# Cross-attention: products with v and the sums of exponents in one pass over the exponents, the halves of a strip exchanged on VectorE

## The chip, the cores and the metric

The kernel runs on one core of one Trainium2 chip. The time is that of the device, in microseconds (us), for one execution of the whole program. The trace names the engines PE (TensorE; PEld its weight loads), DVE (VectorE), ACT (ScalarE), POOL (GpSimd) and SP (SyncE, which issues the transfers).

## The reference

One decoder layer on x of 64 sequences x 128 tokens x 256 channels: a gated recurrence with output gate, a cross-attention on ctx (also 64 x 128 x 256), and a quantized feed-forward part, each followed by a residual and a normalization. The change concerns the cross-attention:

```python
Q, K, V = proj(query, Wq, bq), proj(key, Wk, bk), proj(value, Wv, bv)   # 16 heads of 16 channels
scores = jnp.einsum('bhqd,bhkd->bhqk', Q, K) / SCALE
attn = jax.nn.softmax(scores, axis=-1)
out = jnp.einsum('bhqk,bhkd->bhqd', attn, V)
out = out.transpose(0, 2, 1, 3).reshape(B, S, D)
return out @ Wo.T + bo
```

All arithmetic here is float32.

## The kernel before

Three blocks run one after the other: `recurrence_block`, `attention_block`, `feedforward_block`. `attention_block` covers about 755 to 1532 us of the profiled execution. It takes two sequences (a pair) per step, 32 pairs, and its steps are a software pipeline written out by hand: each engine has a function `step(p, ...)`, and its instructions run in exactly the order of that function; engines wait for each other by counting semaphores. In step p, `front` is the first half of the work for pair p (turn x, finish the recurrence's output `on`, gate, product with w_out, x1), `attn` the attention for pair p-1 (its two sequences are n0 = 2p-2 and n0+1), and `tail` the end of the attention for the second sequence of pair p-2 (n0-1).

For a sequence n, TensorE makes the scores of 16 heads in four banks (`scores`), VectorE takes the maxima (`maxima`, whose end is m_ready), TensorE turns them (L912) and makes the scores again less the maximum (`probs`), and ScalarE writes the exponents (`exps`). A strip is 32 rows of the bank `att_a` (BA), for two heads. `values` fills it: first L932, with weights `ones_half`, for the sums of exponents in the columns DEN, then L938 for the products with v in the columns NUM. Each head's v (16 columns) stands in `v_half` beside 16 zeros, so that two heads add into the two halves of one strip. `inverse` on ScalarE makes 1/sum as exp(-ln(sum)), `att` on VectorE multiplies, `att_out` on TensorE is the product with Wo, and `residual` on VectorE adds x1b (x1 + bo). All of values, att_out and residual use the one bank `att_a`.

On SyncE the loads of a pair (att_x, att_ctx, att_o; att_o is what the recurrence left) wait for x1_ready of an earlier step. `stats_o` on VectorE is the first to read att_o. In the rows, numbers at the end of names are left out: `att_x` as output of L1176 is x1, written by `apply`; `att_res` as output of L1144 is the residual behind att_out; `st_o` is stats_o.

## Time and profile before

| | us |
|---|---|
| median of 3 runs | 2122.64 (2120.15 to 2123.76) |
| the profiled execution, its own time | 2120.45 |
| its span | 2118.7 |
| PE busy | 1970.2 (93%) |
| DVE busy | 1558.1 (74%) |
| ACT busy | 1265.3 (60%) |
| POOL busy | 316.3 (15%) |

The span is that of the instructions in the trace, the time that of the whole execution. Busy shares are averages over three blocks with different limits.

### The profile page before, as it was taken

The page shows a single profiled execution, that of the slowest core. Times are in us where ns is not written, and L with a number is a line of the kernel's source. Part 1 is how long each engine was busy: PE and PEld are TensorE (multiplying, and loading weights), DVE is VectorE, ACT ScalarE, POOL GpSimd, SP SyncE. Part 2 cuts the span into 40 slices and gives each one's busy share as a digit, 9 for nine tenths or more (in the row PEclk, how much of TensorE's full clock was granted, in tenths as well). Part 3 has the DMA queues.
Part 4 walks back from the last instruction along what each step waited for, and adds up shares of the span by engine and source line. Part 5 has one row for each costly group of instructions (what it writes and reads, how often), then busy time and mean ns, then how long its engine had stood idle before and what let it go on. Part 6 is the DMA issues. An engine that isn't in the chain of part 4 may idle for free. (4 is left out here: it accounts for less than half of the span.)

```text
span 2118.7 us, 72804 instructions
## 1 busy us (share of the span) xinstructions
PE 1970.2 (93%) x29431; PEld 1348.3 (64%) x29431; DVE 1558.1 (74%) x2810; ACT 1265.3 (60%) x2047; POOL 316.3 (15%) x324
## 2 busy tenths in 40 slices
PE   7999999999999879999999999999799988799798
PEld 4666666666666667777777777777555433344687
DVE  6777767777777757677767767776545599998887
ACT  4454454454455346766776676667477666688564
POOL 1111211210100111111111111111000033200011
PEclk9999999999999889999999999999899999999999
DMA  4010010010110011100110011000034588689574
GB/s 120 23 33 23 24 32 23 25 31 23 28 28 23 18 51 32 45 30 30 31 44 30 30 42 33 30 30 30 2 149 178 208 312 311 238 337 424 196 263 156
DMA packets 87528, 196.81 MB, mean 93 GB/s; under 512 B 11059, under 2 KB 64566, under 8 KB 87350
## 3 DMA queue, kind: packets, MB, share of 16 engines
q1 hardware_dynamic: 87350, 194.03, 25.8%
q8 instruction: 161, 2.64, 0.5%
q14 instruction: 17, 0.14, 0.0%
HBM read 108.01 MB, written 85.98 MB: 92 GB/s over the span
## 5 line engine op out<-in xcount | busy, mean ns | idle before, releaser
L1349 PE MATMUL ff_twin<-ff_xq,w_uh 128*128 (+1 forms) x1152 | 346.6, 383 | 31.0 <-DVE ff_top L1732 26.5
L1349 PEld LDWEIGHTS ff_twin<-ff_xq,w_uh 128*128 128x128 f16 x1152 | 110.2, 98 | 176.5 <-issue 34.3
L1349 PE MATMUL ff_twin<-ff_xq,w_ul 128*128 (+1 forms) x576 | 219.8, 382 | 0.0
L545 ACT ACTIVATE x<-rec_e,rec_hidden 128x512 f32<-128x512 f32 x256 | 155.8, 701 | 35.5 <-PE rec_e L380 35.5
L1127 DVE TENSOR_REDUCE mneg<-att_s 128x4 f32<-128x512 f32 x256 | 158.9, 682 | 19.3 <-PE att_s L902 18.5
L661 DVE TENSOR_TENSOR x<-rec_x,rec_until 128x512 f32<-128x512 f32 x256 | 158.6, 680 | 17.9 <-PE rec_x L364 17.9
L392 PE MATMUL rec_x<-x 32*32 32x64 f32 x8192 | 146.7, 218 | 17.3 <-DVE x L661 10.4
L392 PEld LDWEIGHTS rec_x<-x 32*32 32x32 f32 x8192 | 125.6, 107 | 53.5 <-issue 53.2
L1030 ACT ACTIVATE att_e<-att_s 128x512 f32<-128x512 f32 x256 | 132.2, 604 | 37.2 <-PE att_s L922 37.2
L349 PE MATMUL rec_f<-rec_xT,w_rec 128*128 128x256 f32 x512 | 136.6, 400 | 0.9 <-ACT rec_v L527 0.9
L341 PE MATMUL rec_f<-w_rec,rec_xT 128*128 128x512 f32 x256 | 128.6, 625 | 6.2 <-DVEq L594 5.1
L697 DVE TENSOR_TENSOR rec_tmp<-rec_x,x 32x256 f32<-32x256 f32 (+1 forms) x192 | 80.8, 421 | 66.2 <-PE rec_x L420 48.5
L1249 POOL TENSOR_TENSOR rs<-mv,half_pow 128x1 f32<-128x1 f32 (+1 forms) x96 | 57.8, 602 | 477.7 <-DVE mv L1171 378.5
L691 DVE TENSOR_TENSOR rec_tmp<-rec_x,x 128x512 f32<-128x512 f32 x128 | 83.8, 682 | 58.6 <-PE rec_x L392 58.6
L288 POOL TENSOR_TENSOR rec_o<-rec_tmp 128x512 f32<-128x512 f32 x32 | 41.1, 1284 | 572.8 <-DVE rec_tmp L714 572.8
L1793 DVE TENSOR_TENSOR ff_out<-ff_whole,s_other 128x1536 f32<-128x1536 int16 x64 | 113.0, 1770 | 17.5 <-ACT s_other L1536 13.3
L349 PEld LDWEIGHTS rec_f<-rec_xT,w_rec 128*128 128x128 f32 x512 | 90.0, 190 | 33.0 <-ACT rec_v L527 11.2
L1797 DVE TENSOR_REDUCE ff_topg<-ff_out 128x1536 f32 (+1 forms) x64 | 110.0, 1741 | 0.2 <-DVE ff_coef L1780 0.2
L545 ACT ACTIVATE x<-rec_e 128x512 f32<-128x512 f32 x64 | 38.1, 597 | 119.2 <-PE rec_e L380 119.2
L1742 DVE TENSOR_REDUCE ff_top<-ff_out 128x1536 f32 (+1 forms) x32 | 56.1, 1754 | 69.9 <-ACT ff_out L1482 69.9
L684 DVE TENSOR_TENSOR x<-x,rec_v 128x2048 f32<-128x2048 f32 x32 | 73.4, 2292 | 43.1 <-ACT x L545 43.1
L1349 PEld LDWEIGHTS ff_twin<-ff_xq,w_ul 128*128 128x128 f16 x576 | 56.8, 99 | 67.9 <-issue 2.1
(251 smaller groups left out, 4429.8 us busy)
## 6 DMA issues: line engine op xcount, KB each, us to landing
raw_scratch<-ff_out SPq DMA_DIRECT2D x32, 768.0 KB, 3.2
ff_in<-raw_scratch SPq DMA_DIRECT2D x32, 768.0 KB, 5.9
gate_scratch<-ff_out SPq DMA_DIRECT2D x28, 768.0 KB, 3.6
ff_in<-gate_scratch SPq DMA_DIRECT2D x28, 768.0 KB, 9.8
product_scratch<-ff_out SPq DMA_DIRECT2D x28, 768.0 KB, 9.4
ff_out<-product_scratch SPq DMA_DIRECT2D x28, 768.0 KB, 6.1
att_x<-in_x SPq DMA_DIRECT2D x32, 256.0 KB, 2.7
att_ctx<-in_ctx SPq DMA_DIRECT2D x32, 256.0 KB, 2.9
```

Source lines behind the costliest of these rows:

```text
L341: T.matmul(bank_[:], xT[:, kc, b * P:(b + 1) * P], wr[:, kc, 2:4].rearrange("p a d -> p (a d)"), start=(kc == 0), stop=False)
L349: m = T.matmul(bank_[:, oc * 2 * P:(oc + 1) * 2 * P], wr[:, kc, i, oc * P:(oc + 1) * P], xT[:, kc], start=(kc == 0), stop=(kc == KC - 1))
L392: m = T.matmul(X[k][rows(c), h * NR * HD:(h + 1) * NR * HD].rearrange("p (r i) -> p r i", r=NR), mt[rows(c), b, hd, rows(c)], e[rows(c), s ...
L545: A.activation(out, E[(s + k) % 2][:], ACT.Exp, bias=hidden[:, asks, r:r + 1] if r < NR else 0.0, scale=-1.0 if asks else 1.0).then_inc(q[ ...
L661: V.tensor_tensor(mt[:, b].rearrange("p (a j m) n -> p j a m n", a=KC, m=2)[:, j], X[j].rearrange("p (a m n) -> p a m n", a=KC, m=2), unti ...
L691: V.tensor_tensor(tmp[:, k * HH:(k + 1) * HH, 0:NR], X[k].rearrange("p (h r i) -> p h r i", r=NR, i=HD), um[:, s, :, k * HH * HD:(k + 1) * ...
L697: V.tensor_tensor(tmp[lanes, b * H:(b + 1) * H, k], bank_[lanes, b * D:(b + 1) * D].rearrange("p (h i) -> p h i", i=HD), e[lanes, s, k, b ...
L1030: A.activation(e[:, b, j], X[j][:], ACT.Exp).then_inc(q["e_ready"], 1)
L1127: V.tensor_reduce(mneg[:, 4 * j:4 * j + 4], X[j].rearrange("p (h k) -> p h k", h=4), AX.X, ALU.max, negate=True).then_inc(q["s_taken"], 1)
L1349: m = T.matmul(bank_[:], weights(wp, kc, a, c), tile[:, xp, kc], start=(i == 0), stop=(i == len(terms) - 1))
L1793: V.tensor_tensor(ob[:, u, s], whole[:, u, s], other[:, s], ALU.mult).then_inc(q["prod"], 1)
L1797: V.tensor_reduce(topg[:, bass.ds(2 * k + s, 1)], ob[:, u, s], AX.X, ALU.max, apply_absolute_value=True).then_inc(q["maxed"], 1)
```

## The change

`v_half` is set to 1 instead of 0 ahead of the attention, so the 16 columns beside each head's v hold ones. One product per head then gives a strip of which one half holds the product with v and the other the sum of exponents, and the products with `ones_half` are gone. Heads of even place have the product in the first half of the strip and those of odd place in the second; each has 128 columns of its own. To divide, ScalarE takes the logarithm of both sets of columns (`logs`), with scale and bias of 1 and 0 in the half that holds the sum and 0 and 1 in the other, so that the other half gives ln 1 = 0; GpSimd adds the two (`both`); ScalarE takes exp(-x) (`inverse`); VectorE gathers the two products into one set of columns (`merge`), exchanges the halves of each strip of the inverses (`stream_shuffle` in `att`), and multiplies. The order of the steps changes on TensorE, ScalarE and VectorE, and one of the two table loads ahead of the logarithms is gone.

```diff
-                G.memset(t["v_half"][:], 0.0).then_inc(qw["cleared"], 1)
+                G.memset(t["v_half"][:], 1.0).then_inc(qw["cleared"], 1)
...
-        ld = sb("att_ld", [P, KC * P])
-        rc = sb("att_rc", [P, KC * P])
+        ld = sb("att_ld", [P, 2, KC, P])
+        rc = ld[:, 1].rearrange("p o q -> p (o q)")
+        sw = sb("att_swapped", [P, KC, P])
...
-        NUM, DEN = BA[:, 0:KC * P], BA[:, KC * P:]
-        own = sb("own", [P, HH])
+        VO = BA.rearrange("p (o k q) -> p k o q", o=KC, k=2)
+        CROSS = [HD + i for i in range(HD)] + list(range(HD))
+        own = th[:, 0:HH]
...
                 def values(n, s, b):
                     wait_if(pe, q["res2_ready"], n)
                     pe.wait_ge(q["e_ready"], NR * n + NR)
-                    for k in range(2):
+                    for c in range(4):
                         for j in range(NR):
-                            T.matmul(DEN[rows(j)].rearrange("p (o q) -> p o q", o=KC), t["ones_half"][:, k],
-                                         e[:, b, j].rearrange("p (o m q) -> p m o q", o=KC, m=2)[:, k],
-                                         start=(k == 0), stop=False, skip_group_check=True)
-                    for oc in range(KC):
-                        for k in range(2):
-                            for j in range(NR):
-                                m = T.matmul(NUM[rows(j), oc * P:(oc + 1) * P],
-                                             t["v_half"][:, s, b, 4 * oc + j, k * 2 * HD:(k + 1) * 2 * HD],
-                                             e[:, b, j, (2 * oc + k) * P:(2 * oc + k + 1) * P],
-                                             start=False, stop=(k == 1), skip_group_check=True)
+                            m = T.matmul(BA[rows(j), c * P:(c + 1) * P],
+                                         t["v_half"][:, s, b, 4 * (c // 2) + j, c % 2 * 2 * HD:(c % 2 + 1) * 2 * HD],
+                                         e[:, b, j, c * P:(c + 1) * P], start=True, stop=True)
                     m.then_inc(q["pv_made"], 1)
...
+                    if front:
                         pe.wait_ge(q["on_ready"], 2 * p + 2)
                         wait_if(pe, q["res1_ready"], p)
                         turn4(F[2], on, q["onT_made"])
                     if tail:
-                        values(n0 - 1, s, 1)
+                        att_out(n0 - 2)
                     if attn:
                         pe.wait_ge(q["x1_ready"], 2 * p)
                         if front:
                             pe.wait_ge(q["xT_ready"], p + 1)
                         turn4(F[0], x1, q["x1T_made"])
+                    if tail:
+                        values(n0 - 1, s, 1)
...
                     if attn:
                         probs(n0 + 1, so, 1)
-                        att_out(n0)
...
+                def logs(n):
+
+                    act.wait_ge(q["pv_made"], n + 1)
+                    wait_if(act, q["crossed"], n)
+                    for k in range(2):
+                        A.activation(ld[:, k], VO[:, k], ACT.Ln, bias=t["part"][:, k:k + 1],
+                                     scale=t["part"][:, 1 - k:2 - k]).then_inc(q["ld_ready"], 1)
+
                 def inverse(n):
-                    A.preload_act_table_set("natural_log_exp_and_others")
-                    act.wait_ge(q["pv_made"], n + 1)
-                    wait_if(act, q["rc_ready"], n)
-                    A.activation(ld[:], DEN, ACT.Ln).then_inc(q["ld_ready"], 1)
-                    act.wait_ge(q["ld_ready"], n + 1)
-                    wait_if(act, q["att_ready"], n)
-                    A.activation(rc[:], ld[:], ACT.Exp, scale=-1.0).then_inc(q["rc_ready"], 1)
+
+                    act.wait_ge(q["ls_ready"], n + 1)
+                    A.activation(rc, ld[:, 0].rearrange("p o q -> p (o q)"), ACT.Exp, scale=-1.0).then_inc(q["rc_ready"], 1)
...
-                    if tail:
-                        inverse(n0 - 1)
                     if attn:
                         act.wait_ge(q["x1T_made"], p)
                         A.activation(flat(x1T), F[0][:], ACT.Copy).then_inc(q["x1T_ready"], 1)
+                    if tail:
+                        logs(n0 - 1)
+                        inverse(n0 - 1)
...
                     if attn:
                         shift_out(n0, 0)
                         exps(n0, 0)
-                        inverse(n0)
+                        A.preload_act_table_set("natural_log_exp_and_others")
+                        logs(n0)
                     if front and has_next(p):
                         context(p + 1)
                     if attn:
                         shift_out(n0 + 1, 1)
+                        inverse(n0)
                         exps(n0 + 1, 1)
...
+                def merge(n):
+
+                    dve.wait_ge(q["ld_ready"], 2 * n + 2)
+                    dve.sem_inc(q["seen"], 1)
+                    V.copy_predicated(VO[:, 0], t["part"][:, 1:2].bitcast(mybir.dt.int32).unsqueeze(2).to_broadcast([P, KC, P]),
+                                      VO[:, 1]).then_inc(q["merged"], 1)
+
                 def att(n):
+
                     dve.wait_ge(q["rc_ready"], n + 1)
-                    V.tensor_tensor(attT.rearrange("p k n -> p (k n)"), NUM, rc[:], ALU.mult).then_inc(q["att_ready"], 1)
+                    wait_if(dve, q["att_ready"], n)
+                    dve.sem_inc(q["seen"], 1)
+                    V.stream_shuffle(sw.rearrange("p o q -> p (o q)"), rc, CROSS).then_inc(q["crossed"], 1)
+                    dve.wait_ge(q["merged"], n + 1)
+                    dve.wait_ge(q["crossed"], n + 1)
+                    V.tensor_tensor(attT[:], VO[:, 0], sw[:], ALU.mult).then_inc(q["att_ready"], 1)
...
                     if tail:
+                        merge(n0 - 1)
                         att(n0 - 1)
...
                     if attn:
                         maxima(n0 + 1)
-                        att(n0)
+                        merge(n0)
                     if front:
                         dve.wait_ge(q["res1_ready"], p + 1)
                         stats(res1, st_1, mv_1, q["var_1"], q["c_stats_1"], p)
                     if attn:
-                        residual(n0, so, 0, p - 1)
+                        att(n0)
                     if front:
                         wait_if(dve, q["x1b_ready"], p)
                         apply(res1, mv_1, rs_1, q["rstd_1"], x1, q["x1_ready"], p)
                     if attn:
+                        residual(n0, so, 0, p - 1)
                         stats2(n0, 0)
                         apply2(n0, 0)
...
+                def both(n):
+
+                    pool.wait_ge(q["ld_ready"], 2 * n + 2)
+                    G.tensor_tensor(ld[:, 0], ld[:, 0], ld[:, 1], ALU.add).then_inc(q["ls_ready"], 1)
+
                 def step(p, s, before, front, attn, tail):
                     n0 = 2 * p - 2
+                    if tail:
+                        both(n0 - 1)
                     if front and has_next(p):
                         power(q["var_o"], p + 2, mv_o[:, :, 1], rs_o[:], q["rstd_o"])
                     if tail:
                         power(q["var_2"], n0, mv_2[:, 1, 1:2], rs_2[:, 1:2], q["rstd_2"])
+                    if attn:
+                        both(n0)
```

The rows below are instructions in program order, of the first of the two steps that a pass of the loop holds (VectorE's is its end and the start of the next step). The first place is TensorE, from the turn of `on` to the products for k. Before:

```order
L867 MATMUL att_f<-ident,att_on 128x128 [waits a_res1_ready,a_on_ready]
L867 MATMUL att_f<-ident,att_on 128x128 x3
L69 REGISTER_ALU
L929 ISA [waits a_res2_ready]
L932 MATMUL att_a<-att_e,ones_half 32x256 [waits a_e_ready]
L932 MATMUL att_a<-att_e,ones_half 32x256 x7
L938 MATMUL att_a<-att_e,v_half 32x128 x16
L974 REGISTER_ALU [waits a_x1_ready]
L867 MATMUL att_f<-ident,att_x 128x128 [waits a_xT_ready]
L867 MATMUL att_f<-ident,att_x 128x128 x3
L875 MATMUL att_f<-att_cT,w_x 128x256 [waits a_cT_ready]
```

and now:

```order
L869 MATMUL att_f<-ident,att_on 128x128 [waits a_res1_ready,a_on_ready]
L869 MATMUL att_f<-ident,att_on 128x128 x3
L940 REGISTER_ALU
L942 MATMUL att_a<-w_x,att_attT 128x256 [waits a_att_ready]
L942 MATMUL att_a<-w_x,att_attT 128x256
L970 REGISTER_ALU [waits a_x1_ready]
L869 MATMUL att_f<-ident,att_x 128x128 [waits a_xT_ready]
L869 MATMUL att_f<-ident,att_x 128x128 x3
L931 ISA [waits a_res2_ready]
L934 MATMUL att_a<-att_e,v_half 32x128 [waits a_e_ready]
L934 MATMUL att_a<-att_e,v_half 32x128 x15
L877 MATMUL att_f<-att_cT,w_x 128x256 [waits a_cT_ready]
```

The att_out of the previous step's first sequence (L942) now stands here, and the products with v (L934) have moved behind the turn of x1.

The second place is ScalarE, from the scaling of `on` (att_ogb) to the queries (att_qm). Before:

```order
L1055 ACTIVATE att_ogb<-att_f,beta,gamma 128x256 [waits a_y_ready]
L1055 ACTIVATE att_ogb<-att_f,beta,gamma 128x256
L1033 ACT_TABLE_LOAD
L1034 ISA
L69 REGISTER_ALU [waits a_pv_made]
L1036 ACTIVATE att_ld<-att_a 128x256 [waits a_rc_ready]
L1039 ACTIVATE att_rc<-att_ld 128x256 [waits a_att_ready,a_ld_ready]
L1061 ACTIVATE att_x1T<-att_f 128x512 [waits a_x1T_made]
L1065 ACTIVATE att_kT<-att_f,bk 128x256 [waits a_k_made]
L1065 ACTIVATE att_kT<-att_f,bk 128x256
L1069 REGISTER_ALU
```

and now:

```order
L1056 ACTIVATE att_ogb<-att_f,beta,gamma 128x256 [waits a_y_ready]
L1056 ACTIVATE att_ogb<-att_f,beta,gamma 128x256
L1060 ACTIVATE att_x1T<-att_f 128x512 [waits a_x1T_made]
L1031 ISA
L69 REGISTER_ALU [waits a_pv_made]
L1034 ACTIVATE att_ld<-att_a,part 128x256 [waits a_crossed]
L1034 ACTIVATE att_ld<-att_a,part 128x256
L1040 ACTIVATE att_ld<-att_ld 128x256 [waits a_ls_ready]
L1067 ACTIVATE att_kT<-att_f,bk 128x256 [waits a_k_made]
L1067 ACTIVATE att_kT<-att_f,bk 128x256
L1071 REGISTER_ALU
```

The table load is gone, x1T is copied ahead of the logarithms, and the exponential (L1040) waits for GpSimd's sum, with kT behind it.

The third place is VectorE, from the largest values of x2 (x_top) to the statistics of att_o. Before:

```order
L1161 REGISTER_ALU [waits a_x2_ready]
L1161 TENSOR_REDUCE x_top<-x 128x1
L1136 REGISTER_ALU
L1137 TENSOR_TENSOR att_attT<-att_a,att_rc 128x256 [waits a_rc_ready]
L69 REGISTER_ALU [waits a_loaded1]
L1166 BN_STATS st_o<-att_o 128x6 [waits a_on_ready]
```

and now:

```order
L1175 REGISTER_ALU [waits a_x2_ready]
L1175 TENSOR_REDUCE x_top<-x 128x1
L1138 ISA
L1140 COPY_PREDICATED att_a<-part,att_a 128x2x128 [waits a_ld_ready]
L1145 REGISTER_ALU
L1148 STREAM_SHUFFLE att_swapped<-att_ld 128x256 [waits a_rc_ready,a_att_ready]
L1151 TENSOR_TENSOR att_attT<-att_a,att_swapped 128x256 [waits a_crossed,a_merged]
L69 REGISTER_ALU [waits a_loaded1]
L1180 BN_STATS st_o<-att_o 128x6 [waits a_on_ready]
```

One instruction behind one wait has become three behind three waits, the last for the shuffle's own result.

## Rows read from the trace of the kernel before

**Rows 1.** Stretches: busy of PE, PEld, DVE, ACT, POOL; PE clock; transfer share; GB/s.
```profile
800.00:1500.00 700.00, 687.34 (x8692) 518.11 (x8689) 497.06 (x1345) 478.72 (x870) 111.66 (x149) 1.00 0.10 33
1510.00:1514.00 4.00, 3.51 (x30) 2.04 (x29) 1.59 (x5) 0.75 (x2) 0.00 (x0) 0.50 0.02 4
```

**Rows 2.** By tile: ns min/median/max, first and last start.
```profile
L1262 POOL TENSOR_TENSOR att_x1b<-att_x,bo x32: 1272/1280/1290, 778.0 to 1500.4; 128x512 f32<-128x512 f32 x32
```

**Rows 3.** Waits from 800 to 1500 us: total, times, longest.
```profile
DVE st_o L1166 <- DMA att_o<-rec_scratch: 29.9, 29, 1.7
...
PEld att_f L912 <- DVE mparts L1133: 17.6, 53, 0.3
```

**Rows 4.** In order of time, 1099 to 1110 us: start, duration, engine, line, operation.
```profile
1100.84 0.22 DVE L1133 TENSOR_TENSOR mparts<-mneg,mparts 128x64 bf16<-128x64 f32 x1
1100.99 0.41 DVE L1137 TENSOR_TENSOR att_attT<-att_a,att_rc 128x256 f32<-128x256 f32 x1
...
1102.29 1.13 PE L947 MATMUL att_a<-w_x,att_attT 128*128 128x256 f32 x4
...
1102.38 2.07 ACT L1030 ACTIVATE att_e<-att_s 128x512 f32<-128x512 f32 x4 [0.57 <-PE att_s L922]
1102.61 0.17 DVE L1171 TENSOR_SCALAR mv<-mv 128x2 f32<-128x2 f32 x1
...
1103.26 0.60 PE L867 MATMUL att_f<-ident,att_x 128*128 128x128 f32 x4
1103.46 0.42 DVE L1144 TENSOR_TENSOR att_res<-att_a,att_x1b 128x256 f32<-128x256 f32 x1 [0.68 <-PE att_a L947]
...
1103.80 0.72 DVE L1176 TENSOR_SCALAR att_x<-att_res,mv,rs 128x256 f32<-128x256 f32 x2
1104.30 0.63 ACT L1049 ACTIVATE att_xT<-att_f 128x512 f32<-128x512 f32 x1
...
1104.50 1.07 PE L932 MATMUL att_a<-att_e,ones_half 128*32 128x256 f32 x16 [0.20 <-ACT att_e L1030]
...
1105.38 1.06 PE L938 MATMUL att_a<-att_e,v_half 128*32 128x128 f32 x32
...
1105.85 1.28 ACT L1033 ACT_TABLE_LOAD   x1
...
1106.37 0.66 PE L867 MATMUL att_f<-ident,att_x 128*128 128x128 f32 x4
...
1106.86 1.89 PE L875 MATMUL att_f<-att_cT,w_x 128*128 128x256 f32 x8
...
1107.14 0.38 ACT L1036 ACTIVATE att_ld<-att_a 128x256 f32<-128x256 f32 x1
1107.56 0.42 ACT L1039 ACTIVATE att_rc<-att_ld 128x256 f32<-128x256 f32 x1
...
1108.01 0.42 DVE L1137 TENSOR_TENSOR att_attT<-att_a,att_rc 128x256 f32<-128x256 f32 x1 [0.49 <-ACT att_rc L1039]
...
1109.64 0.75 DVE L1166 BATCH_NORM_STATS2 st_o<-att_o 128x6 f32<-128x256 f32 x2 [1.21 <-DMA att_o<-rec_scratch]
```

**Rows 5.** In order of time, the second maxima of the same step.
```profile
1117.77 0.69 DVE L1210 TENSOR_TENSOR att_yT<-att_silu,att_ogb 128x512 f32<-128x512 f32 x1 [0.19 <-DVE att_silu L1206]
...
1124.38 0.23 DVE L1133 TENSOR_TENSOR mparts<-mneg,mparts 128x64 bf16<-128x64 f32 x1
...
1124.80 0.23 PE L912 MATMUL att_f<-ident_b,mparts 128*128 128x128 bf16 x1
```

**Rows 6.** In order of time, ScalarE's pair with two tiles, and the residual.
```profile
1110.85 1.02 ACT L1071 ACTIVATE att_qm<-att_f,bq_half,half 128x256 f32<-128x256 f32 x2 [0.15 <-PE att_f L882]
...
1112.46 0.42 DVE L1144 TENSOR_TENSOR att_res<-att_a,att_x1b 128x256 f32<-128x256 f32 x1
```

**Rows 7.** GpSimd's groups by form: busy us, mean ns, idle before.
```profile
L1262 POOL TENSOR_TENSOR att_x1b<-att_x,bo 128x512 f32<-128x512 f32 x32 | 41.0, 1282 | 34.8 <-DVE att_x L1176 34.8
...
L1249 POOL TENSOR_TENSOR rs<-mv,half_pow 128x1 f32<-128x1 f32 x64 | 35.5, 555 | 99.2 <-DVE mv L1153 99.2
```

More of the change, by code:

```diff
@@ L816, in attention_block @@
             k_made k_ready on_ready onT_made ogb_ready y_ready v_made v_ready wout_made res1_ready x1_ready x1b_ready
-            s_made s_taken m_ready mt_made mt_ready t_made e_ready pv_made ld_ready rc_ready
+            s_made s_taken m_ready mt_made mt_ready t_made e_ready pv_made ld_ready ls_ready rc_ready merged crossed seen
             att_ready wo_made res2_ready x2_ready var_o rstd_o var_1 rstd_1 var_2 rstd_2
@@ L1098, in constants @@
                     ident = t["ident"]
-                    c.did(V.tensor_reduce(own[:], ident.rearrange("p (v d) -> p v d", v=HH), AX.X, ALU.add))
+                    c.did(V.tensor_reduce(own, ident.rearrange("p (v d) -> p v d", v=HH), AX.X, ALU.add))
                     c.did(V.tensor_reduce(t["pick"][:], ident.rearrange("p (g h) -> p h g", h=H), AX.X, ALU.add))
-                    c.did(V.memset(t["ones_half"][:], 0.0))
                     c.wait()
-                    c.did(V.tensor_reduce(t["half"][:], own.rearrange("p (j m) -> p m j", m=2), AX.X, ALU.add))
-                    for m in range(2):
-                        c.did(V.memset(t["ones_half"][:, m, m * HD:(m + 1) * HD], 1.0))
+                    c.did(V.tensor_reduce(t["part"][:], own.rearrange("p (j m) -> p m j", m=2), AX.X, ALU.add))
                     c.did(V.tensor_scalar(t["gamma"][:], t["gamma"][:], 0.5, None, ALU.mult))
@@ L1108, in constants @@
                     c.wait()
-                    c.did(V.tensor_scalar(t["half"][:], t["half"][:], 1.0 / HD ** 0.5, None, ALU.mult))
+                    c.did(V.tensor_scalar(t["half"][:], t["part"][:], 1.0 / HD ** 0.5, None, ALU.mult))
                     c.did(V.tensor_copy(t["ident_b"][:], ident[:]))
@@ L1951, in decoder_layer @@
             t.update({
-                "half": se("half", [P, 2]), "bq_half": se("bq_half", [P, 2, KC]), "ones_half": se("ones_half", [P, 2, 2 * HD]),
+                "half": se("half", [P, 2]), "bq_half": se("bq_half", [P, 2, KC]), "part": se("part", [P, 2]),
                 "mparts": se("mparts", [P, P // H, H], BF16), "pick": se("pick", [P, H]), "pick_b": se("pick_b", [P, H, P], BF16),
```

## The prediction

> **What bounds the kernel now.** The diff touches only the attention part, so I read that stretch alone. First the sums over 800 to 1500 us [rows 1]: TensorE is busy 687.3 of 700 us, idle 0.42 a step, at a granted clock of 1.00, VectorE 497.1, ScalarE 478.7, GpSimd 111.7. Taken alone this says that TensorE is the bound and that every product removed is time won. The row of the pair's last GpSimd product [rows 2] gives the period: 32 pairs start between 778.0 and 1500.4, so 23.30 us each.
>
> Then the waits [rows 3], because a share of 98% does not exclude a second loop of the same length. VectorE waits at stats_o for the landing of att_o in all 29 steps of the stretch, 29.9 us in all or 1.03 each; TensorE's transpose of the maxima (L912) waits for VectorE's mparts 53 times of 60. A loop that runs through VectorE and a transfer should then be visible in one step in order of time, and it is [rows 4, 5]. Call M the end of the second maxima, 1100.84 + 0.22 = 1101.06. From there: TensorE transposes, adds the maxima back, and makes att_out from 1102.29; the residual starts when it lands, 1103.46; x1 is written from 1103.80 to 1104.52 (L1176); this lets SyncE issue the loads of the pair after next, and att_o lands for stats_o at 1109.64. From 1109.64 VectorE has no idle time of weight until its next maxima; yT (L1210) lets TensorE make the product with w_out and the second scores, these the second maxima, and the next M is 1124.38 + 0.23 = 1124.61 [rows 5]. So stats_o to M is 14.97 us, and M to stats_o is 8.58 here; this step's transfer wait is 1.21 and the mean is 1.03, so 8.40 is typical. 8.40 + 14.97 = 23.37, the whole period. **The loop over VectorE and the transfer is closed with no slack; TensorE is only nearly as long.**
>
> **What the removed products are worth.** The sums of exponents (L932) start at 1104.50 and the products with v (L938) at 1105.38 [rows 4]: 0.88 us per call, 64 calls, 56.3 us of TensorE. One call stands between the second scores and the second maxima's transpose. That transpose starts at 1124.80, 0.19 after M [rows 5], and has to wait for it with or without the 0.88. The other stands ahead of the turn of x1, from where TensorE has slack up to the first maxima, which VectorE starts only when its own work behind stats_o is done. Both are off the loop: I cost the removal at 0 as long as the loop over VectorE holds; without that cover it is the 56.3 us.
>
> **What is added.** The exponents' sums now lie in the same bank as the products, so four things replace one logarithm and one product: two logarithms with scale and bias from tiles, an addition on GpSimd, a copy_predicated and a stream_shuffle on VectorE. On VectorE, `merge` takes the old place of the product behind the second maxima and by the nearest row, a 128x256 operation on att_a (L1137), costs the same 0.42, so var_1 is ready as before at 1102.61 + 0.17 = 1102.78. Then `att` stands ahead of the writing of x1: shuffle 0.42, a wait for its own result (0.19, as ahead of yT [rows 5]), product 0.42, end 1103.81; x1 starts 0.07 before that recorded end, as unheld VectorE instructions do (L1133 to L1137), at 1103.74 against 1103.80 before. The x1 and transfer part of the loop keeps its length, the residual having moved behind x1.
>
> The other half of a step is different. TensorE's order is now: turn x, turn on, att_out(n0-2), turn x1, values(n0-1). I follow it on the clock of the shown step [rows 4]:
> - att_ready 1103.81, att_out from 1103.87 (for handovers between engines I take 0.03 to 0.09; rows show 0.03, from L1039's end 1107.98 to 1108.01, and 0.04, from L947's end 1103.42 to 1103.46); the group behind it starts 0.97 later, 1104.84.
> - the turn of x1 also needs xT (L1049), ready 1104.93: it starts 1105.00 and takes 0.49 (1106.37 to 1106.86).
> - values waits for res2_ready: att_out's end 1103.87 + 1.13 = 1105.00, residual to 1105.46. values from 1105.55, 1.06, end 1106.61. Before, it ended at 1106.44.
> - two logarithms: 1.02 for a pair that reads scale and bias from tiles [rows 6], against 0.38 for one with neither (L1036). From 1106.67 to 1107.69. The table load of 1.28 us ahead of the old pair is gone, but it ended at 1107.13, only 0.7 us after the products, so it saves little here.
> - GpSimd's addition, 128x256: not in the trace. Bounds: half of the 128x512 row's 1.28, 0.64, and the whole of it, 1.28 [rows 7]; the straight line from the 128x1 row's 0.56 gives 0.92. I take 0.80, between the half and the line. 1107.77 to 1108.57.
> - exponential 0.42 (L1039), 1108.63 to 1109.05; shuffle 1109.08 to 1109.50; own wait 0.19; product 0.42, end 1110.11; stats_o can start at 1110.08.
>
> Before, att was done at 1108.01 + 0.42 = 1108.43 and VectorE then waited for the transfer until 1109.64. That idle time is the cover of the new chain, and it is too short: M to stats_o becomes 1110.08 - 1101.06 = 9.02 against 8.40, **+0.62 us a step**. What is late next: behind att(n0-1) on VectorE stand stats_o, apply_o, the residual, and the first maxima, without idle time to absorb it, so M moves by as much. On ScalarE kT moves behind the exponential and with it the second query; kT, a pair much like the one of 1.02, ends near 1110.0, query and att_out(n0-1) take 1 us each, 1112.0; the residual behind it started at 1112.46 [rows 6] and is now 0.4 later: covered. ScalarE's exponential of the even half goes between mT and the exponents, where ScalarE was idle for 0.57 (L1030): room for 0.42, covered.
>
> Sum: 29 steps have stats_o behind att, 29 x 0.62 = 18.0. In the drain, where nothing follows to hide it, two chains at the end each gain 0.64 of logarithms, 0.94 of an addition with its handovers, 0.61 of a shuffle with its wait, and lose 0.88 of products: 1.3 each, of which I take 0.2 as hidden, 2.4 together. 2120.45 + 18.0 + 2.4 = 2140.9 against the profiled execution's own time; the median of the three runs lies 2.2 above that execution, so 2143.
>
> [...] The 128x512 row shows 2.5 ns a column [rows 7]. [...]
>
> **The ends of the unknown costs.** Low: addition 0.64 (-0.16), shuffle as one of L1176's pair of 0.72, 0.36 (-0.12 for two), logarithms 2 x 0.38 as if scale and bias were free (-0.26): +0.08 a step, 2122.6 + 2.3 + 2.4 = 2127. High: addition 1.28 (+0.48), each shuffle as an operation of twice the columns, L1210's 0.69 (+0.54): +1.64 a step, 47.6 us, 2173. copy_predicated has the same two ends, but at att it lies in VectorE's idle time ahead of the shuffle, and at the second maxima an excess of 0.27 would delay x1 and then att_out: another 0.27 a step at most, 8 us. I take 0.42 for both, the price of the row that moves as many columns of the same bank. All ends at once is unlikely; I keep 2127 to 2160 as this case's own range.
>
> **Rivals.**
> - *TensorE is the bound after all* (the other side). If the loop over VectorE has slack that the waits hide, each period gives back up to 2 x 0.88: 2122.6 - 56 = 2066, less if only one call counts (2094). For it: 98% busy. Against: the m_ready waits and the transfer wait in all 29 steps. It decides if M to M without TensorE's removed work came out below 23.1 us. 9%.
> - *The chain fits under the transfer*: the pieces cost their low ends, or TensorE reaches values earlier because x and on are turned before. Then the loop is x1's, -0.06 x 29 = -1.7, plus 2.4: 2123. 16%.
> - *The clock falls.* TensorE would be busy 22.9 - 1.8 = 21.1 of 23.9 us, 88%, in gaps below 1 us. In the drain, where TensorE already waits more, the clock was 0.50, the 1.2 GHz level, from 1510 to 1514 us [rows 1]. A step at that level needs about 42 us of TensorE; three of 30 such steps cost 3 x 18 = 54: about 2195. Against it: no step is likely to hold a gap over 1 us. The Trainium skill, TensorE: Matmul & The Clock Gate, "A second HAM failure mode", tells of short idle times between groups that make the clock swing; by that rule this case would come true, while the rows at 98% busy cannot show it. 5%.
>
> **How the numbers follow.** The forecast has 70%, the rivals 9, 16 and 5. A measurement of this kernel tells 0.2%, 4.2 us, from no change. Slower: 68 of the 70, and 5, and 1 of the 16: 0.74. Faster: 9, and 2 of the 16: 0.11. Same: 0.15. The range 2119 to 2160 takes in the forecast's own and the hidden chain; it leaves out the TensorE case, the clock and the forecast's upper tail.
>
> **What would show it.** Period about 23.9 by the x1b row. stats_o no longer released by att_o's transfer but standing directly behind the product of att; GpSimd's addition near 0.8 and the pair of logarithms near 1.0; TensorE idle time up from 0.4 to about 2.8 a step, with the transpose of the maxima still waiting for mparts. If the transfer still releases stats_o in every step, the chain was priced too high, and the time is near 2123; if the transpose waits for nothing and the period is near 22, my reading of the loop was wrong.

## The result and the profile after

The changed kernel takes 2153.6 us (median of 4 runs, 2149.4 to 2156.2) against 2123.1 of the kernel before in the same measurement: a ratio of 1.0144, 95% interval 1.0127 to 1.016. The forecast was slower, 2143 in a range of 2119 to 2160.

The head of the page of the changed kernel, and its windows from 800 to 1500 us (length, busy time and instructions of PE, PEld, DVE, ACT, POOL, granted clock, DMA share, GB/s):

```profile
span 2152.6 us, 71255 instructions
...
PE 1972.4 (92%) x28407; PEld 1338.1 (62%) x28407; DVE 1621.7 (75%) x2999; ACT 1255.3 (58%) x2079; POOL 362.6 (17%) x388
```

```profile
800.00:1500.00 700.00, 664.89 (x7455) 490.77 (x7454) 538.56 (x1474) 452.47 (x868) 151.25 (x203) 1.00 0.10 33
```

TensorE is busy 665 us of 700 where it was busy 687 [rows 1], at the same full clock. Its idle time a step rose from 0.4 to 1.2 us, less than the 2.8 of the forecast; where the rest of the removed work went, the first experiment shows. In a shorter loop a smaller share could mean time won; here the loop is longer. By tile, the pair's last GpSimd product gives the period, and the rows under it the new links of the chain (ns min/median/max, first and last start):

```profile
L1287 POOL TENSOR_TENSOR att_x1b<-att_x,bo x32: 1259/1271/1279, 780.1 to 1527.5; 128x512 f32<-128x512 f32 x32
```

```profile
L1034 ACT ACTIVATE att_ld<-att_a,part x128: 553/560/564, 796.6 to 1556.5; 128x256 f32<-128x256 f32 x128
L1270 POOL TENSOR_TENSOR att_ld<-att_ld x64: 721/722/729, 797.7 to 1557.1; 128x256 f32<-128x256 f32 x64
L1040 ACT ACTIVATE att_ld<-att_ld x64: 407/412/417, 799.2 to 1557.9; 128x256 f32<-128x256 f32 x64
...
L1140 DVE COPY_PREDICATED att_a<-part,att_a x64: 418/428/430, 798.7 to 1557.3; 128x256 f32<-128x256 int32 x64
...
L1148 DVE STREAM_SHUFFLE att_swapped<-att_ld x64: 437/442/456, 800.3 to 1558.5; 128x256 f32<-128x256 f32 x64
L1151 DVE TENSOR_TENSOR att_attT<-att_a,att_swapped x64: 424/425/427, 800.9 to 1559.1; 128x256 f32<-128x256 f32 x64
```

The period is (1527.5 - 780.1) / 31 = 24.11 us against 23.30 [rows 2]. The waits of the changed kernel from 800 to 1500 us (total, times, longest):

```profile
POOL att_ld L1270 <- ACT att_ld L1034: 290.4, 58, 9.2
...
ACT att_ld L1040 <- POOL att_ld L1270: 24.2, 29, 0.8
...
PEld att_f L914 <- DVE mparts L1134: 21.3, 57, 0.5
...
DVE att_swapped L1148 <- ACT att_ld L1040: 18.1, 29, 1.2
...
DVE st_o L1180 <- DMA att_o<-rec_scratch: 0.8, 2, 0.6
```

The wait of 29.9 us for the transfer [rows 3] has become 0.8; in its place VectorE waits for the end of the chain of logarithms, addition and exponential in all 29 steps. In order of time, one step of the changed kernel, from the second maxima of the step before it to its own:

```profile
1089.61 0.22 DVE L1134 TENSOR_TENSOR mparts<-mneg,mparts 128x64 bf16<-128x64 f32 x1
...
1093.61 0.66 PE L869 MATMUL att_f<-ident,att_x 128*128 128x128 f32 x4
...
1094.29 1.08 PE L934 MATMUL att_a<-att_e,v_half 128*32 128x128 f32 x32
...
1095.52 1.02 ACT L1034 ACTIVATE att_ld<-att_a,part 128x256 f32<-128x256 f32 x2 [0.57 <-PE att_a L934]
...
1096.61 0.72 POOL L1270 TENSOR_TENSOR att_ld<-att_ld 128x256 f32<-128x256 f32 x1 [0.84 <-ACT att_ld L1034]
...
1097.37 0.42 ACT L1040 ACTIVATE att_ld<-att_ld 128x256 f32<-128x256 f32 x1 [0.83 <-POOL att_ld L1270]
...
1097.99 0.44 DVE L1148 STREAM_SHUFFLE att_swapped<-att_ld 128x256 f32<-128x256 f32 x1
...
1098.54 0.42 DVE L1151 TENSOR_TENSOR att_attT<-att_a,att_swapped 128x256 f32<-128x256 f32 x1
...
1098.88 0.74 DVE L1180 BATCH_NORM_STATS2 st_o<-att_o 128x6 f32<-128x256 f32 x2
...
1112.91 0.72 POOL L1270 TENSOR_TENSOR att_ld<-att_ld 128x256 f32<-128x256 f32 x1 [9.19 <-ACT att_ld L1034]
1113.27 0.41 DVE L1132 CAST mparts<-mneg 128x64 bf16<-128x64 f32 x1
...
1113.72 0.22 DVE L1134 TENSOR_TENSOR mparts<-mneg,mparts 128x64 bf16<-128x64 f32 x1
```

Read it from one M (the end of the second maxima) to the next. This step's M ends at 1113.72 + 0.22 = 1113.94, the one before it a period earlier, at 1089.61 + 0.22 = 1089.83. From there to stats_o are 1098.88 - 1089.83 = 9.05 us, and from stats_o to M 15.06. This step is one of the shorter ones: over the 29 steps of the stretch the means are 9.15 and 15.05, against 8.40 and 14.93 before (24.20 together; the first and last periods of the block are shorter, so the period over all is 24.11). The last three rows show what the forecast did not have: the cast of the second maxima, 0.20 elsewhere, takes 0.41, while GpSimd's addition for the other sequence runs (1112.91 to 1113.63).

The 33.9 us by which the span grew (2152.6 - 2118.7) lie as follows. Start of the attention, first x1b at 780.1 instead of 778.0: 2.1; in the experiments below, which leave all ahead of the attention alone, this start lies anywhere from 778.1 to 784.5, so one execution of each kernel cannot put the 2.1 down to the change. 31 periods: 747.4 - 722.4 = 25.0. The drain, from the last x1b to the first large product of the feed-forward part: 1527.5 to 1573.9 against 1500.4 to 1541.4, 46.4 - 41.0 = 5.4. The rest of the feed-forward part: 1.4.

### The profile page after: what moved, and what is told of

Its sections match the earlier page's. It is cut to its first block and busy times, and to the rows that moved or that the text cites. A ratio compares the mean times of both kernels' runs of the same rounds, so it can differ in the third digit from the quotient of the medians.

```text
span 2152.6 us, 71255 instructions
## 1 busy us (share of the span) xinstructions
PE 1972.4 (92%) x28407; PEld 1338.1 (62%) x28407; DVE 1621.7 (75%) x2999; ACT 1255.3 (58%) x2079; POOL 362.6 (17%) x388
## 5 line engine op out<-in xcount | busy, mean ns | idle before, releaser
L918 PE MATMUL att_s<-att_qm,att_kT 32*128 32x256 f32 x1024 | 141.8, 433 | 1.0 <-DVE mneg L1128 1.0
L1270 POOL TENSOR_TENSOR att_ld<-att_ld 128x256 f32<-128x256 f32 x64 | 46.3, 723 | 325.0 <-ACT att_ld L1034 325.0
```

Of the source, the lines that this page charges most:

```text
L918: T.matmul(X[j][:, oc * 2 * P:(oc + 1) * 2 * P].rearrange("p (m q) -> p m q", m=2), kT[rows(j), s, oc, toks], qm[rows(j), oc, :, toks], st ...
```

## Experiments

Times are medians, ratios are to the kernel before in the same batch (2122.1, 2122.2 and 2123.4 us), with 95% intervals; the period is always (last - first x1b) / 31 of the profiled execution. The changed kernel was not run again in these batches, so against it compare the ratios (1.0144) and the periods (24.11).

**The kernel before without the products for the sums.** What is their removal alone worth?

```diff
-                    for k in range(2):
-                        for j in range(NR):
-                            T.matmul(DEN[rows(j)]..., t["ones_half"][:, k], ...)
...
-                                             start=False, stop=(k == 1), skip_group_check=True)
+                                             start=(k == 0), stop=(k == 1), skip_group_check=True)
...
-                    A.activation(ld[:], DEN, ACT.Ln)
+                    A.activation(ld[:], NUM, ACT.Exp, scale=0.001)
```

> The kernel before with nothing changed but that the products with ones (L932, 0.88 us a call, 64 calls) are left out; the first activation of the inverse reads the products with v instead (an exponential of the same shape), so the division is by a wrong number. Theory (the loop over VectorE and the transfer of att_o bounds a step): the freed 56 us turn into idle time of TensorE, the period stays at 23.3 us, time 2123 within 6 us. Rival (TensorE is the bound, the loss of the change came from what it added): up to 56 us faster, about 2067.

Measured: 2123.8 us, ratio 1.0007 (0.9994 to 1.002), period 23.40. Its windows row and its transfer wait:

```profile
800.00:1500.00 700.00, 668.33 (x7724) 507.59 (x7725) 495.10 (x1341) 470.16 (x866) 111.49 (x149) 1.00 0.11 33
```

```profile
DVE st_o L1161 <- DMA att_o<-rec_scratch: 32.3, 29, 2.1
```

The time did not move, and VectorE waits for the transfer as before. TensorE's idle time grew from 12.7 to 31.7 us of 700, by 19 us only, though 60 calls of 0.88 us, 53 us, are gone from the stretch. The other 35 us are in the rows of the scores made again (`probs`, L916), of the kernel before and of this one: busy time of PE and PEld from that line alone, then one group of each in order of time.

```profile
800.00:1500.00 700.00, 90.13 (x960) 41.43 (x960) 1.00 0.10 33
```

```profile
800.00:1500.00 700.00, 125.03 (x960) 61.46 (x960) 1.00 0.11 33
```

```profile
1124.00 0.86 PE L916 MATMUL att_s<-att_qm,att_kT 32*128 32x256 f32 x8
```

```profile
1109.71 1.73 PE L916 MATMUL att_s<-att_qm,att_kT 32*128 32x256 f32 x8
```

The 960 instructions are the same and each is as long as before (median 0.426 us), but they are spread out: TensorE reaches them about 0.9 us earlier, and each must wait until VectorE has taken the maxima from its bank. Their recorded lengths bridge those waits, which then count as busy. On an engine that is busy 98% of the stretch, the removed work was worth nothing. The rival by which TensorE is the bound (up to -56 us) is refuted.

**The changed kernel without GpSimd's addition.**

```diff
-                    act.wait_ge(q["ls_ready"], n + 1)
+                    act.wait_ge(q["ld_ready"], 2 * n + 2)
...
-                        both(n0 - 1)
-                        both(n0)
```

> The changed kernel with GpSimd's addition of the two logarithms left out: the exponential reads the first logarithm alone and waits for both, so the half of the rows has a wrong divisor. Theory (the chain from the products with v to the end of att is too long for the cover of the transfer): the chain loses the 0.72 us of the addition and a handover of 0.1, stats_o is released by att_o's landing again, and the cast of the maxima, which takes 0.41 us where it overlaps the addition and 0.20 elsewhere, goes back to 0.20. Period from 24.1 to 23.3 or 23.4 us, time about 2130. Rival (VectorE's added work is the cause): no VectorE instruction goes, time stays near 2154, or 2147 with the cast's part.

Measured: 2131.3 us, ratio 1.0053 (1.0033 to 1.0072), period 23.36, transfer wait 2.2 us in all. With the addition go its 0.72 and its handover from the chain, and the stretching of the cast, and the period is as long as that of the kernel before, though shuffle, merge and the pair of logarithms remain. So 0.75 of the 0.81 us a step, 22 of the 30 us, hang on the addition. One part of the expectation missed: the transfer releases stats_o in 3 steps only, so this chain (8.57 us from M to stats_o on average, 8.40 before) still sets the loop, and that the period is about the old one is no sign that the old loop is back.

**The changed kernel without both copy_predicated.** Is it VectorE's load?

```diff
-                    V.copy_predicated(VO[:, 0], ..., VO[:, 1]).then_inc(q["merged"], 1)
+                    dve.sem_inc(q["merged"], 1)
```

> The changed kernel with both copy_predicated (0.43 us each, two a step) left out: att multiplies the first set of columns alone, which is wrong for half of the heads. Theory: one copy lies in VectorE's idle time ahead of the shuffle, the other ahead of x1, whose turn waits for xT and not for it, so nothing moves, 2154 within 5 us. Rival (VectorE's load is the bound): 0.7 to 0.8 us a step less, about 2130.

Measured: 2153.4 us, ratio 1.0146 (1.0126 to 1.0166), period 24.02. Waits of this kernel, same stretch:

```profile
DVE att_swapped L1147 <- ACT att_ld L1040: 37.7, 29, 1.9
```

VectorE does 17.6 us less in 700 and waits 19.6 us longer for the exponential (18.1 in the changed kernel). The two copies are not what costs the time. The shuffles, 0.44 each, stand in the chain itself, and no run takes them out.

**The kernel before with one addition on GpSimd that nobody reads,** 128x256, once a step, at the place of the even sequence's addition. Does the mere presence of the addition cost anything?

```diff
+                def both(n, p):
+                    pool.wait_ge(q["ld_ready"], n + 1)
...
+                    G.tensor_tensor(idle[:], t["bo"][:], t["bv"][:], ALU.add)...
...
+                    if attn:
+                        both(n0, p)
```

> The kernel before with one useless addition on GpSimd a step (128x256, constants into a tile that nobody reads, released by the logarithm of the even half, where the changed kernel adds). Theory (GpSimd and VectorE get in each other's way): the cast of the second maxima (L1131) takes about 0.41 us instead of 0.20 in the steps, it is on the loop, so the period grows by 0.2 us and the time by 6, to about 2129. Rival (the cast is longer in the changed kernel for another reason): casts stay at 0.20 and the time at 2123.

Measured: 2131.7 us, ratio 1.0051 (1.0034 to 1.0067), period 23.57. In order of time, one step of this kernel, and another one of it:

```profile
1034.55 0.73 POOL L1255 TENSOR_TENSOR att_idle<-bo,bv 128x256 bf16<-128x256 f32 x1 [9.40 <-ACT att_ld L1037]
1034.69 0.64 DVE L1132 CAST mparts<-mneg 128x64 bf16<-128x64 f32 x1
```

```profile
1011.13 0.73 POOL L1255 TENSOR_TENSOR att_idle<-bo,bv 128x256 bf16<-128x256 f32 x1 [9.60 <-ACT att_ld L1037]
1011.30 0.63 DVE L1134 TENSOR_TENSOR mparts<-mneg,mparts 128x64 bf16<-128x64 f32 x1
```

An addition on which nothing waits costs 0.27 us a step. The cast begun inside it, or the tensor_tensor behind the cast, does not end before the addition does (the addition ends at 1035.28 and the cast at 1035.33; 1011.86 and 1011.93 in the other step); both read and write SBUF, and take 0.20 and 0.22 alone. The Trainium skill, SBUF — State Buffer, "Who interferes with whom", has VectorE and GpSimd share one pair of ports: a cast can enter a two-port mode, and then whoever issues first holds the pair for the whole instruction and the other blocks; a tensor_tensor with both inputs in SBUF contends with GpSimd's reads. The trace agrees: behind an addition begun first, 0.64 for 0.20 and 0.63 for 0.22. In which mode the cast runs, no row shows.

**The changed kernel with the even sequence's addition held** until the second maxima are through.

```diff
                     if attn:
+                        pool.wait_ge(q["m_ready"], n0 + 2)
                         both(n0)
```

> The changed kernel, with GpSimd's addition of the even half held back until the maxima of the odd half are done (one wait more on GpSimd). Theory (the addition blocks VectorE's cast while it runs): all casts take 0.20 us, M comes 0.22 earlier, but ScalarE's exponential and with it the exponents start up to 0.1 later; net 0.1 to 0.2 us a step, time 2147 to 2151. Rival (the cast's length has no effect on the step): 2154.

Measured: 2149.2 us, ratio 1.0132 (1.0106 to 1.0159), period 23.93. Casts of the maxima, by tile, in the changed kernel and in this one:

```profile
L1132 DVE CAST mparts<-mneg x64: 194/197/599, 790.5 to 1549.0; 128x64 bf16<-128x64 f32 x64
```

```profile
L1132 DVE CAST mparts<-mneg x64: 194/195/197, 790.9 to 1544.8; 128x64 bf16<-128x64 f32 x64
```

No cast is stretched any more, and the period falls by 0.18 to the 23.9 of the forecast. The time falls by 4.4 us, less than 31 x 0.18 = 5.6: the drain of this execution is 48.4 us (1522.3 to 1570.7). The intervals of the two ratios overlap (1.0127 to 1.016 for the changed kernel), so the gain is shown by the casts and the period and not by the time.

**att_o loaded a step earlier,** with a semaphore of its own, in both kernels. Is the transfer wait of the kernel before on the loop?

```diff
+                def both_loads(pair, slot, last=False):
+                    if not last:
+                        sp.wait_ge(q["on_ready"], 2 * pair)
+                        load_o(pair + 1, 1 - slot)
+                    sp.wait_ge(q["x1_ready"], 2 * (pair - 1))
+                    load(pair, slot)
...
-                    dve.wait_ge(a_loaded[s], 48 * (before + 1))
+                    dve.wait_ge(o_loaded[s], 16 * (before + 1))
```

> The kernel before, with the load of att_o issued a whole step earlier (as soon as apply_o has read its slot) instead of behind x1; x and ctx are loaded as before. Theory (the loop is closed through this transfer): stats_o no longer waits for it (1.03 us a step before), and a step shrinks until TensorE is the bound, 22.9 us of work and some small waits: period 22.9 to 23.2, 4 to 12 us faster, 2110 to 2118. Rival (the transfer's wait is idle time that costs nothing): the wait goes, the time stays at 2122.

> The changed kernel with the same earlier load of att_o and nothing else. Theory: stats_o already waits for att's product and not for the transfer (0.8 us of waiting in 29 steps), so nothing moves, 2154 within 4 us. Rival (the transfer still belongs to the loop of the changed kernel): faster by 10 or more.

Measured: the kernel before falls to 2118.8 us, ratio 0.9984 (0.9974 to 0.9994), period 23.16; the changed one stays at 2152.3, ratio 1.0143 (1.0126 to 1.016), period 24.10. The first has this row:

```profile
800.00:1500.00 700.00, 690.79 (x8749) 522.47 (x8748) 501.56 (x1352) 482.27 (x875) 113.46 (x151) 1.00 0.11 32
```

VectorE no longer waits for the transfer at all, so it did close the loop of the kernel before, but the period falls by 0.14 us only, a little less than expected. With 690.8 of 700 us busy TensorE is the likely next bound; no run takes products out of this kernel, so that is argued. For the changed kernel the transfer no longer matters. The gain of 0.16% is within what I called no change, although its interval leaves out 1.

**stats_o ahead of the attention product on VectorE,** in the kernel before and in the changed one, with att_o loaded early in both; in the changed one GpSimd's power for stats_o goes ahead of the addition as well.

```diff
+                    if front and has_next(p):
+                        stats_o(p + 1, 1 - s, before + s)
                     if tail:
                         merge(n0 - 1)
                         att(n0 - 1)
                     if front and has_next(p):
-                        stats_o(p + 1, 1 - s, before + s)
                         apply_o(p + 1, 1 - s)
```

> The kernel before with the same two edits as the changed kernel in the run on the order (earlier load of att_o, stats_o ahead of att). Theory: VectorE has slack then and TensorE with the sums' products is the bound at 22.9 us and small waits, so no faster than with the earlier load alone, 2110 to 2118, and slower than the changed kernel with the same edits if that reaches under 22.9. Rival (the products with ones cost nothing even then): as fast as that one.

> The changed kernel with the earlier load of att_o, and on VectorE stats_o of the next pair ahead of merge and att of the odd half, and on GpSimd its power ahead of the addition. Theory (a chain of waits, not VectorE's load, sets the step): the statistics, their power and their waits (2.1 us from att's end to apply_o) now lie in the idle time while ScalarE and GpSimd make the inverse; the step shrinks by 1 to 1.5 us until TensorE (21.1 us of work) or the first scores are late: period 22.5 to 23.0, time 2105 to 2120, faster than the kernel before. Rival (VectorE's work is the bound): the same work in another order gives the same time, 2154.

Measured: the kernel before 2118.4 us, ratio 0.9987 (0.9977 to 0.9996), period 23.15, no more than the early load alone; these two are the fastest kernels of the study. The changed kernel 2262.0 us, ratio 1.0665 (1.0647 to 1.0683), period 27.53: my expectation missed by 140 us. Its windows row and a step of it in order of time:

```profile
800.00:1500.00 700.00, 609.12 (x6488) 453.48 (x6487) 475.76 (x1288) 394.00 (x757) 130.66 (x178) 0.93 0.09 28
```

```profile
1111.10 1.02 ACT L1051 ACTIVATE att_ld<-att_a,part 128x256 f32<-128x256 f32 x2 [0.57 <-PE att_a L951]
...
1114.22 0.70 POOL L1283 TENSOR_TENSOR rs_o<-mv_o,half_pow 128x2 f32<-128x2 f32 x1 [2.86 <-DVE mv_o L1202]
...
1114.88 0.72 POOL L1288 TENSOR_TENSOR att_ld<-att_ld 128x256 f32<-128x256 f32 x1
...
1115.64 0.42 ACT L1057 ACTIVATE att_ld<-att_ld 128x256 f32<-128x256 f32 x1 [3.51 <-POOL att_ld L1288]
...
1116.84 2.07 PE L901 MATMUL att_f<-att_x1T,w_x 128*128 128x256 f32 x4 [3.09 <-ACT att_kT L1084]
...
1118.70 1.91 PE L959 MATMUL att_a<-w_x,att_attT 128*128 128x256 f32 x4
```

The logarithms are done at 1112.12, but the addition stands in GpSimd's queue behind a power that waits for stats_o, and starts at 1114.88. ScalarE waits 3.51 us for it with kT queued behind, TensorE 3.09 us for kT, and then groups that take 1.03 and 1.13 us elsewhere run at the lower of the two clock levels, 1.91 and 2.07: an effect on the clock that I had left out here. Such a wait for kT comes 25 times in the stretch, 71.4 us in all.

**The same with the addition first again on GpSimd.**

```diff
+                    if tail:
+                        both(n0 - 1)
                     if front and has_next(p):
                         power(q["var_o"], p + 2, mv_o[:, :, 1], rs_o[:], q["rstd_o"])
-                    if tail:
-                        both(n0 - 1)
```

> As the run that was 6.5% slower (changed kernel, earlier load of att_o, stats_o ahead of merge and att), but GpSimd's addition of the odd half stands ahead of the power of stats_o again. Theory: in that run the addition stood behind a power that waits for VectorE's late stats_o, ScalarE's exponential waited 3.5 us for it and kT behind it, TensorE stood still for 3.1 us and its clock fell to the 1.2 GHz level for the groups behind that gap. With the addition first the gap is gone, the granted clock is 1.00, and the step loses the statistics' share of the chain: 0.6 to 1.0 us under the changed kernel's 24.1, 2120 to 2136. Rival (stats_o ahead of att is bad by itself): still over 2200.

Measured: 2148.4 us, ratio 1.0118 (1.01 to 1.0136), period 23.98, clock 1.00. The gap of 3 us is gone, so the explanation of the run before holds, but of the 16 to 32 us below the changed kernel that I expected only 4 came. In its trace the cast is stretched more than before:

```profile
1111.35 0.72 POOL L1288 TENSOR_TENSOR att_ld<-att_ld 128x256 f32<-128x256 f32 x1 [9.72 <-ACT att_ld L1051]
1111.52 0.60 DVE L1149 CAST mparts<-mneg 128x64 bf16<-128x64 f32 x1
```

**This one with the first maxima ahead of the residual** on VectorE. (The expectation starts from, and compares with, the kernel of the paragraph above.)

```diff
-                    if tail:
-                        residual(n0 - 1, s, 1, p - 2)
-                        stats2(n0 - 1, 1)
                     if attn:
                         maxima(n0)
+                    if tail:
+                        residual(n0 - 1, s, 1, p - 2)
+                        stats2(n0 - 1, 1)
```

> As the first kernel of this call, and VectorE's first maxima stand ahead of the residual and statistics of the odd half. Theory: the first maxima are then ready as soon as their scores are, TensorE waits for nothing in the first half of a step, and what is left of its idle time is the second maxima and att's product: period 23.2 to 23.5, 2123 to 2132. Rival (VectorE's amount of work sets the step): the same time as the first kernel of this call.

Measured: 2157.9 us, ratio 1.0167 (1.0149 to 1.0185), period 24.23: a miss in sign. In order of time:

```profile
1102.76 2.48 DVE L1145 TENSOR_REDUCE mneg<-att_s 128x4 f32<-128x512 f32 x4 [1.66 <-PE att_s L921]
...
1105.67 0.42 DVE L1175 TENSOR_TENSOR att_res<-att_a,att_x1b 128x256 f32<-128x256 f32 x1
...
1107.87 0.69 DVE L1243 TENSOR_TENSOR att_yT<-att_silu,att_ogb 128x512 f32<-128x512 f32 x1 [0.20 <-DVE att_silu L1239]
...
1108.61 1.99 PE L909 MATMUL att_f<-w_out,att_yT 128*128 128x256 f32 x8 [0.55 <-DVE att_yT L1243]
```

The maxima wait 1.66 us for scores that come only behind the attention product and its product with Wo, and the residual now delays yT and the product with w_out. No order that I tried brings the changed kernel near the old one.

## Why the prediction was right

- **The sum.** The profiled execution took 2154.3 us where 2140.9 was added up. Of the 13.4 us that were missed, 7.0 are in the periods (25.0 for 18.0), 3.0 in the drain, and 3.5 in the start of the attention and the rest of the feed-forward part, of which the forecast had nothing. Against the median the miss is 10.6 only, and the difference is luck: I had added 2.2 us because the profiled execution of the kernel before lay below its median, and that of the changed kernel lay 0.7 above.
- **The loop and the worth of the removed products (0).** Shown by two runs: taking the products out of the kernel before changes nothing, and taking the transfer out of its loop shortens the period. The forecast of 2.8 us of idle time a step on TensorE was too high as the profile counts it (1.2); most of the rest is inside the rows of the scores (L918 125.2 us in the stretch, L916 90.1 before).
- **M to stats_o, 9.02 forecast from 8.40, measured 9.05 in the shown step and 9.15 on average.** The parts miss both ways: addition 0.72 (0.80 taken), shuffle 0.44 and 0.01 for its mask load (0.42), own wait behind the shuffle 0.11 (0.19), logarithms 1.02 (1.02), copy_predicated 0.43 (0.42). What cancels the two that were priced too high are handovers, for which I had taken 0.03 to 0.09: from the products with v to the logarithms 0.15 (1095.37 to 1095.52), from the exponential to the shuffle 0.20 with the mask load (1097.79 to 1097.99). That 9.02 comes so close to 9.05 is in part luck. The cover was gone as said: the transfer releases stats_o 2 times where it did 29 times.
- **stats_o to M, kept at its old length.** It grew by 0.12 on average (14.93 to 15.05), the stretching of the cast less small gains elsewhere; here and in the handovers above the +0.62 a step failed in size (0.81 by the period). The step of the forecast that left this out was "ScalarE's exponential of the even half goes between mT and the exponents ... covered": I followed that half's logarithms and exponential and priced its addition at nothing beside VectorE's cast. The blocking costs 0.21 by the cast's row, and 0.18 by the run that holds the addition, whose period is the forecast's 23.9. Over 31 periods that is 5.6 to 6.5 us, and I had counted 29 periods, another 1.2.
- **The drain, 2.4 taken, 5.4 found.** Windows of the drain, of the kernel before and of the changed one:

```profile
1518.00:1538.00 20.00, 9.98 (x145) 6.58 (x138) 10.39 (x29) 7.16 (x12) 1.09 (x2) 0.76 0.01 2
```

```profile
1545.00:1565.00 20.00, 12.27 (x132) 8.13 (x131) 9.47 (x26) 6.13 (x12) 2.54 (x4) 0.59 0.00 1
```

In order of time, the last product with Wo of the kernel before, and the last two of the changed one:

```profile
1527.96 1.13 PE L947 MATMUL att_a<-w_x,att_attT 128*128 128x256 f32 x4 [1.40 <-DVE att_attT L1137]
```

```profile
1552.31 2.07 PE L942 MATMUL att_a<-w_x,att_attT 128*128 128x256 f32 x4 [0.26 <-DVE att_attT L1151]
...
1559.55 2.07 PE L942 MATMUL att_a<-w_x,att_attT 128*128 128x256 f32 x4 [3.57 <-DVE att_attT L1151]
```

The granted clock is 0.59 instead of 0.76, and TensorE, idle for 3.57 us ahead of its last product with Wo, takes 2.07 us for it instead of the 1.13 of the kernel before, whose idle time there is 1.40. I had counted the links and not the clock between them. The two products at the lower level stand on the last chain and take 1.9 of the 3 us; the rest is not separated, and that nothing but the clock is behind it is not tested. The drain also varied between kernels (48.4 with the held addition).
- **The rivals.** TensorE as the bound: refuted. The chain hidden under the transfer: refuted, since the transfer releases stats_o in 2 steps of 29. The clock: in the loop it stayed at 1.00, but one order of instructions showed what it costs when a gap does open (0.93).

What stays open: why moving the statistics gave 0.1 us a step and not the 0.6 to 1.0 expected. By its trace the attention product comes 0.7 us later after M, by what stands ahead of it on VectorE, and att_out 0.3 later; TensorE's next 9.4 us, from att_out to the second scores, run nearly without idle time; and the cast takes 0.60 us instead of 0.41. There is a second path besides: kT stands behind the exponential on ScalarE and lets TensorE make the second half of the queries 8.7 us after M, with the statistics moved or not, and att_out stands right behind it. No run separates these.

## What to carry to other kernels

Where one engine is busy 98% of a loop, still follow one period through the waits: a second loop of the same length, here over VectorE and a load, made every product removed from TensorE worth nothing; and a busy share can hide waits between instructions of one group. Before adding work to a path, find the idle time that is to cover it (1.2 us here) and add up the links with their handovers, an operation on GpSimd with two of them above all; and look at what GpSimd's operation runs beside, since the addition that nobody waited for cost 0.27 us a step. When an instruction is moved in one engine's queue, ask what waits behind it: the power ahead of the addition cost 3.5 us a step (27.53 against 23.98), with the drop of the clock that it brought.

## What the runs showed of the hardware

- A 128x256 addition on GpSimd with SBUF operands holds up a 128x64 cast on VectorE until it ends: 0.41, 0.60 and 0.64 us instead of 0.20; or the tensor_tensor behind the cast, 0.63 instead of 0.22.
- The same kind of addition on GpSimd takes 0.72 us at 128x256 and 1.27 at 128x512.
- In the loop the granted clock stayed at 1.00 where no idle time of TensorE was above 0.6 us (recorded busy 664.9 of 700 us in the changed kernel, 652.2 with the first maxima ahead). With a gap of 2.9 us on average in each period of 27.5 it was 0.93, and the groups behind the gap took 1.91 to 2.07 instead of 1.03 to 1.13.
- Recorded lengths of products overlap their neighbours': the same 960 products of L916, 0.426 us each in the median, count as 90.1 us busy where they follow closely and as 125.0 where they wait for VectorE to read their banks.
- copy_predicated over 128x256 elements in PSUM took 0.43 us, as much as a tensor_tensor (0.42); a stream_shuffle of 128x256 0.44 and 0.01 for its mask.
- ScalarE's logarithm of 128x256 took 0.56 us with scale and bias from tiles, against 0.38 without [rows 4].
